# Feed-forward of a decoder layer: the last two chunks batch by batch, and a batch's norm inside the next batch's visits

### Which function is being tuned?

```python
g = (xf @ gate_w.T) * gate_s          # 512 -> 1408
u = (xf @ up_w.T) * up_s
hdn = silu(g) * u
out = (hdn @ down_w.T) * down_s       # 1408 -> 512
x = layernorm(x + out)                # over the 512 features
```

### Which lines change?

The weights get a second set of buffers (high and low parts, and the two scale columns), used by chunk 9; chunk 10 uses the first. Chunks 9 and 10 are then visited as b0c9, b0c10, b1c9, b1c10 and so on, with both chunks' weights held. Gate/up and down of chunk 10 are transposed one visit and two visits after those of chunk 9: gate/up of chunk 10 in the last visit of chunk 8, where the low part of chunk 9's down weights now precedes the adds, and down of chunk 10 in the first paired visit. Batch b-1's statistics and aggregate stand at the head of VectorE's visit (b, 9), its apply at the head of visit (b, 10); GpSimd takes the inverse deviation ahead of h_lo of visit (b, 9). Batch 3 keeps its statistics between its own adds and its norm at the end. In the paired visits the down projection uses two PSUM banks for all batches.

```diff
-        gu_hi = sb("gu_hi", [P, 2, D], F32R)
-        gu_lo = sb("gu_lo", [P, 2, D], F32R)
-        down_hi = sb("down_hi", [P, D], F32R)
-        down_lo = sb("down_lo", [P, D], F32R)
+        gu_his = sb("gu_hi", [P, 2, 2, D], F32R)
+        gu_los = sb("gu_lo", [P, 2, 2, D], F32R)
+        down_his = sb("down_hi", [P, 2, D], F32R)
+        down_los = sb("down_lo", [P, 2, D], F32R)
...
-        now = sb("now", [P, 2])
+        nows = sb("now", [P, 2, 2])
...
+        LAST = IC - 1
+        PAIRED = 4 * (IC - 2)
+
+        def spare(c):
+
+            return 1 if isinstance(c, int) and c == LAST - 1 else 0
+
         def x_bank(b, k):
 
             return gub[k // 2][k % 2] if b == 0 else trb[k % 2]
 
-        def down_bank(b, t):
-
-            return trb[t - 2] if b < 2 and t >= 2 else dnb[t % 2]
+        def side(v, b):
+
+            return v % 2 if paired(v) else b % 2
+
+        def paired(v):
+
+            return isinstance(v, int) and v >= PAIRED
+
+        def down_bank(v, b, t):
+
+            return trb[t - 2] if b < 2 and t >= 2 and not paired(v) else dnb[t % 2]
...
-        def each_chunk(eng, body):
-
-            body(0, True, False)
-            with eng.Fori(1, IC - 1) as c:
-                body(c, False, False)
-            body(IC - 1, False, True)
+        def each_visit(eng, visit):
+
+            def chunk(c):
+                for b in range(B):
+                    end = isinstance(c, int) and c == IC - 3 and b == B - 1
+                    c1, b1 = (c, b + 1) if b < B - 1 else (c + 1, 0)
+                    visit(c * B + b, c, b, c1, b1, c + 1 if b == 2 else LAST if end else None,
+                          c + 1 if b == 3 else None)
+
+            chunk(0)
+            with eng.Fori(1, IC - 3) as c:
+                chunk(c)
+            chunk(IC - 3)
+            for b in range(B):
+                visit(PAIRED + 2 * b, IC - 2, b, LAST, b, None, LAST if b == 0 else None)
+                visit(PAIRED + 2 * b + 1, LAST, b, IC - 2 if b < B - 1 else None, b + 1, None, None)
...
-            def body(c, first, last):
-                for b in range(B):
-                    low_h(c * B + b, b)
-                    if b == 0 and not last:
-                        scale_down(c + 1)
-                    if last:
-                        norm.inverse_deviation(pool, b, 2 * B + b)
-
-            each_chunk(pool, body)
+            def visit(v, c, b, c1, b1, next_gu, next_down):
+                if isinstance(c, int) and c == IC - 2 and b:
+                    norm.inverse_deviation(pool, b - 1, 2 * B + b - 1)
+                low_h(v, b)
+                if b == 0 and not (isinstance(c, int) and c == LAST):
+                    scale_down(c + 1)
+
+            each_visit(pool, visit)
+            norm.inverse_deviation(pool, B - 1, 3 * B - 1)
...
-                        if not (isinstance(c, int) and c == 0):
+                        if not (isinstance(c, int) and c in (0, LAST)):
...
-                    if b >= 2 or b == 0 and t < 2:
+                    if paired(v):
+                        pe.wait_ge(added, 4 * v + t - 1)
+                    elif b >= 2 or b == 0 and t < 2:
...
+            def visit(v, c, b, c1, b1, next_gu, next_down):
+                first = isinstance(c, int) and c == 0
+                if first and b < B - 1:
+                    pe.wait_ge(xlo_ready, (b + 2) * KT)
+                if next_down is not None:
+                    transpose_down(next_down)
+                if c1 is not None:
+                    gate_up(v + 1, c1, b1, b + 2 if first and b < 2 else None)
+                if first and b < 2:
+                    pe.wait_ge(xlo_ready, (b + 3) * KT)
+                project_down(v, c, b, next_gu)
+
+            each_visit(pe, visit)
...
-                wait(act, down_done, 16 * c)
-                nc.scalar.copy(down_hi[:, :], trb[0]).then_inc(down_hi_ready, 1)
+                if not (isinstance(c, int) and c == LAST - 1):
+                    wait(act, down_done, 16 * (c - 1 if isinstance(c, int) and c == LAST else c))
+                nc.scalar.copy(down_his[:, spare(c), :], trb[0]).then_inc(down_hi_ready, 1)
...
+            def visit(v, c, b, c1, b1, next_gu, next_down):
+                if isinstance(c, int) and c == 0 and b < 2:
+                    high_x(b + 2)
+                if c1 is not None:
+                    tanh(v + 1, c1, b1)
+                if next_gu is not None and next_down is None:
+                    high_gu(next_gu)
+                if c1 is not None:
+                    high_h(v + 1, b1)
+                if next_down is not None:
+                    high_down(next_down)
+                    if next_gu is not None:
+                        high_gu(next_gu)
+
+            each_visit(act, visit)
...
+            def finish(b):
+                dve.wait_ge(norm.stats_ready, 2 * B + b + 1)
+                norm.aggregate(b)
+
+            def visit(v, c, b, c1, b1, next_gu, next_down):
+                first, before_last = isinstance(c, int) and c == 0, isinstance(c, int) and c == IC - 2
+                if first and b == 0:
+                    norm.apply(dve, B - 1, 0, 2 * B - 1)
+                if first and b < 2:
+                    low_x(b + 2)
+                if paired(v) and b:
+                    if before_last:
+                        dve.wait_ge(added, 4 * v)
+                        norm.statistics(b - 1, b - 1)
+                        finish(b - 1)
+                    else:
+                        norm.apply(dve, b - 1, b - 1, 2 * B + b - 1)
+                if next_down is not None:
+                    take_scales(next_down)
+                if c1 is not None:
+                    inner(v + 1, c1, b1)
+                if next_down is not None and next_gu is not None:
+                    low_down(next_down)
+                add_out(v, b, next_gu, c1 is None)
+                if next_down is not None and next_gu is None:
+                    low_down(next_down)
+                if c1 is None:
+                    finish(b)
+                    norm.apply(dve, b, b, 2 * B + b)
+
+            each_visit(dve, visit)
```

More of the change, by code:

```diff
@@ L1504, in low_h @@
                 pool.wait_ge(h_hi_ready, v + 1)
-                nc.gpsimd.tensor_tensor(h_lo[:, b % 2, :], h[:, b % 2, :], h_hi[:, b % 2, :].bitcast(F32),
+                nc.gpsimd.tensor_tensor(h_lo[:, side(v, b), :], h[:, side(v, b), :], h_hi[:, side(v, b), :].bitcast(F32),
                                         ALU.subtract).then_inc(h_lo_ready, 1)
@@ L1559, in gate_up @@
                     for k in range(KT):
-                        mm = mm3(pe, gub[b % 2][w],
-                                 (gu_hi[:, w, k * P:(k + 1) * P], gu_lo[:, w, k * P:(k + 1) * P]),
+                        mm = mm3(pe, gub[side(v, b)][w],
+                                 (gu_his[:, spare(c), w, k * P:(k + 1) * P], gu_los[:, spare(c), w, k * P:(k + 1) * P]),
                                  (xT_hi[:, k, b * T:(b + 1) * T], xT_lo[:, k, b * T:(b + 1) * T]), k == 0, k == KT - 1)
@@ L1575, in project_down @@
                     s = slice(t * P, (t + 1) * P)
-                    mm3(pe, down_bank(b, t), (h_hi[:, b % 2, s], h_lo[:, b % 2, s]), (down_hi[:, :], down_lo[:, :]),
+                    mm3(pe, down_bank(v, b, t), (h_hi[:, side(v, b), s], h_lo[:, side(v, b), s]),
+                        (down_his[:, spare(c), :], down_los[:, spare(c), :]),
                         True, True).then_inc(down_done, 1)
@@ L1621, in high_gu @@
                     act.wait_ge(guT_done, 2 * c + w + 1)
-                    nc.scalar.copy(gu_hi[:, w, :], trb[w]).then_inc(gu_hi_ready, 1)
+                    nc.scalar.copy(gu_his[:, spare(c), w, :], trb[w]).then_inc(gu_hi_ready, 1)
             def high_down(c):
                 act.wait_ge(downT_done, c + 1)
-                wait(act, down_done, 16 * c)
-                nc.scalar.copy(down_hi[:, :], trb[0]).then_inc(down_hi_ready, 1)
+                if not (isinstance(c, int) and c == LAST - 1):
+                    wait(act, down_done, 16 * (c - 1 if isinstance(c, int) and c == LAST else c))
+                nc.scalar.copy(down_his[:, spare(c), :], trb[0]).then_inc(down_hi_ready, 1)
             def tanh(v, c, b):
@@ L1632, in tanh @@
                 wait(act, scale_now, c + 1)
-                nc.scalar.activation(h[:, b % 2, :], gub[b % 2][0], ACT.Tanh, scale=now[:, 0:1])\
+                nc.scalar.activation(h[:, side(v, b), :], gub[side(v, b)][0], ACT.Tanh, scale=nows[:, spare(c), 0:1])\
                     .then_inc(tanh_ready, 1)
@@ L1638, in high_h @@
                 wait(act, down_done, 4 * (v - 1))
-                nc.scalar.copy(h_hi[:, b % 2, :], h[:, b % 2, :]).then_inc(h_hi_ready, 1)
+                nc.scalar.copy(h_hi[:, side(v, b), :], h[:, side(v, b), :]).then_inc(h_hi_ready, 1)
             def high_x(b):
@@ L1673, in low_gu @@
                     dve.wait_ge(gu_hi_ready, 2 * c + w + 1)
```

(22 more changed lines are left out.)

### What does the profiler show before the change?

One profiled execution on the slowest core, in us unless ns is written; L12 is line 12 of the kernel. 1 busy time (PEld: TensorE's weight loads), 2 busy tenths in 40 slices (PEclk: granted clock), 3 DMA queues, 4 the chain that ended last, 5 costly groups with the idle time before them and its releaser, 6 DMA issues. The chain is left out here.

```text
span 2120.7 us, 31692 instructions
## 1 busy us (share of the span) xinstructions
PE 2029.0 (96%) x11828; PEld 1451.4 (68%) x11828; DVE 1383.0 (65%) x2227; ACT 780.3 (37%) x1916; POOL 512.4 (24%) x566
## 2 busy tenths in 40 slices
PE   7899999999999999999999969999999789999996
PEld 5787777877777777777877744343433377777774
DVE  4566666666566666566666649999999355555557
ACT  2323232332323223232232314888888621121110
POOL 3123142151242143142332221222211011111111
PEclk9999999999999999999999977999999999999998
DMA  4000100101001001001000001111010000000002
GB/s 159 1 1 11 36 1 11 35 11 35 1 11 35 1 11 35 1 11 36 1 11 1 1 4 24 24 28 27 24 30 12 18 28 15 30 15 30 15 15 80
DMA packets 58439, 46.48 MB, mean 22 GB/s; under 512 B 14416, under 2 KB 47184, under 8 KB 58320
## 3 DMA queue, kind: packets, MB, share of 16 engines
q1 hardware_dynamic: 58320, 44.85, 7.1%
HBM read 32.78 MB, written 4.19 MB: 17 GB/s over the span
## 5 line engine op out<-in xcount | busy, mean ns | idle before, releaser
L1323 DVE TENSOR_REDUCE x_nm<-x_ps 128x1 f32<-128x512 f32 x512 | 322.1, 682 | 26.4 <-PE x_ps L1132 23.0
L1300 ACT ACTIVATE x_prob<-x_ps 128x512 f32<-128x512 f32 x512 | 278.6, 604 | 63.6 <-PE x_ps L1154 63.1
L65 PE MATMUL a_ps<-a_vg_hi,a_xT_lo 128*128 128x512 f32 x512 | 210.7, 412 | 1.9 <-DVE a_vg_lo L859 1.9
L67 PE MATMUL a_ps<-a_vg_hi,a_xT_hi 128*128 128x512 f32 x512 | 201.2, 393 | 0.0
L66 PE MATMUL a_ps<-a_vg_lo,a_xT_hi 128*128 128x512 f32 x512 | 200.5, 392 | 0.0
L1132 PE MATMUL x_ps<-x_ks,x_qs 64*128 64x512 f32 x512 | 196.4, 476 | 2.6 <-DVE x_nm L1323 1.5
L1154 PE MATMUL x_ps<-x_qs,x_ks 64*128 64x512 f32 x512 | 185.4, 452 | 4.5 <-ACT x_prob L1300 4.4
L1132 PEld LDWEIGHTS x_ps<-x_ks,x_qs 64*128 64x128 f32 x512 | 83.8, 193 | 132.8 <-DVE x_nm L1323 82.8
L65 PE MATMUL a_ps<-a_xT_hi,a_qks_lo 128*128 128x512 f32 x384 | 157.5, 410 | 2.1 <-DVE a_xT_lo L714 2.1
L735 DVE SCALAR_TENSOR_TENSOR a_gate<-a_gate,a_ps 128x256 f32<-128x256 f32 x128 | 51.9, 406 | 158.5 <-ACT a_gate L643 158.5
L67 PE MATMUL a_ps<-a_xT_hi,a_qks_hi 128*128 128x512 f32 x384 | 150.9, 393 | 0.0
(11 more groups left out here) (172 smaller groups left out, 4478.1 us busy)
## 6 DMA issues: line engine op xcount, KB each, us to landing
a_raw_vg<-in_L_attn_Wv_dram SPq DMA_DIRECT2D x8, 512.0 KB, 4.6
a_raw_vg<-in_L_attn_Wg_dram SPq DMA_DIRECT2D x8, 512.0 KB, 6.4
a_raw_qks<-in_L_attn_Wo_dram SPq DMA_DIRECT2D x8, 512.0 KB, 3.5
out_dram<-acc SPq DMA_DIRECT2D x8, 512.0 KB, 3.1
x_ks<-x_ks SPq DMA_DIRECT2D x30, 128.0 KB, 2.3
x_xrows<-acc SPq DMA_DIRECT2D x13, 256.0 KB, 2.8
acc<-in_x_dram SPq DMA_DIRECT2D x3, 1024.0 KB, 9.9
f_raw_down<-in_L_ffn_down_w_dram SPq DMA_DIRECT2D x11, 256.0 KB, 2.8
```

The lines of the kernel that those rows point to most:

```text
L65: pe.matmul(out, w_lo, x_hi, start=start, stop=False)
L67: return pe.matmul(out, w_hi, x_hi, start=False, stop=stop)
L1300: nc.scalar.activation(prob[:, s % 4, par, :], score_bank(q, s, par), ACT.Exp, scale=X_SCALE).then_inc(exp_done[par], 1)
L1323: nc.vector.tensor_reduce(nm[:, q % 2, i % 4, par, i // 4:i // 4 + 1], max_bank(u, q, i, par), AX.X, ALU.max, negate=True).then_inc(max_re ...
```

### What were the times without the change?

| | |
|---|---|
| median of 3 runs | 2120.73 us (2118.53 to 2121.41) |
| the profiled execution: own time, span | 2122.47 us, 2120.7 us |
| busy over the span: PE, DVE, ACT, POOL | 96%, 65%, 37%, 24% |
| PE busy in 2040 to 2060, 2090 to 2100, 2100 to 2112 us | 19.84, 6.83, 6.35 us |
| granted clock in the same three stretches | 1.00, 0.73, 0.66 |
| DVE busy in the same three stretches | 11.38, 8.00, 9.87 us |
| last stretch, mean of one: add, first and second product of inner | 683, 683, 752 ns |
| h_hi, down_hi, down_lo, inverse deviation (second operation) | 622, 588, 691, 1006 ns |
| one matmul start to the next in gate/up at clock 1.00 | 0.23 us |

### What was expected?

TensorE was taken to bound the feed-forward until about 2083 us, then VectorE the last chunk; 8.8 and 0.6 us gained (-9.4) plus 5.5 given back made -3.9, so 2116.8 us, 8 in 10 between 2112.5 and 2120.8.

### Did it help?

The edit hardly moved the run time (-0.16%).

| | before | after |
|---|---|---|
| median, 20 runs each | 2120.21 us (2117.45 to 2122.57) | 2116.68 us (2115.05 to 2119.39) |
| ratio | | 0.9984, 95% interval 0.9977 to 0.9991 |
| span of the profiled execution | 2120.7 us | 2116.5 us |
| PE, DVE, ACT, POOL busy | 2029.0, 1383.0, 780.3, 512.4 us | 2027.0, 1380.9, 780.8, 513.0 us |

The change gains 3.5 us; 2116.8 was forecast. From there the last gate/up starts 64.97 us later before and 70.24 after, and the end lies 99.2 us later before and 94.9 after.

The account below looks back on a forecast made before the run.

Parts of the forecast that it names:

- VectorE, and not GpSimd's queue, sets the end: Last chunk before the change: the norm stretches VectorE's visit to about 10.8 us against TensorE's 8.2, so TensorE starves.
- that long apply: Tail after the change: apply of batch 2 taken at the old kernel's length, ending at 12.9 us after the last gate/up starts.
- The gain of the tail: From the start of the last gate/up to the end: 25.5 us in place of 34.3, a gain of 8.8.
- The gap at the last visit of chunk 8: Chunk 10's transposes wait for down_lo of chunk 9: a gap of 2.2 us, 2.4 with the queue behind it.
- The clock: Behind the gap at chunk 8's last visit the clock halves: perhaps 1.6 us more, even odds or better, counted as 1.1.
- The wait for h_lo behind the deviation: Paired visits: h_lo follows the deviation on GpSimd, so down starts 0.9 us late; 1.8 for the two earlier visits.
- The two banks: Down projection in the paired visits: bank waits give back 0.2 us.
- The sum: Whole kernel: -9.4 us gained and 5.5 given back make -3.9 us.
- TensorE's idle time at 2083 us: Just ahead of the last gate/up in the old kernel: 0.6 us of TensorE's idle time is gained.

### Why was the prediction right, and which steps missed?

**The main cause.** In the kernel before, VectorE set the end of the last chunk, since every visit there held a whole norm, about 10.8 us of VectorE against 8.2 us of TensorE. With the norm of batches 0 to 2 left out the old kernel took 2109.3 us in place of 2120.6, and TensorE's idle time ahead of the down matmuls fell from 9.0 to 0.6 us. The change spreads that norm, in two parts, over visits in which VectorE has time. The tail from the start of the last gate/up to the end fell from 34.26 to 24.65 us, by 9.6 us. The change gave 5.3 us back ahead of that gate/up, and 4.3 us are left by the traces, 3.5 by the medians. With the three waits that it had made taken out the changed kernel took 2108.2 us, 8.5 less than as it stands (7.6 by the trace): the change could have gained nearly the whole price of the norm and lost two thirds of it to waits of its own making.

**VectorE, and not GpSimd's queue, sets the end.** It was forecast from the long visits, although the profile puts the longest wait, 5.0 us, down to h_lo, which stood behind the inverse deviation in GpSimd's queue. The waits for h_lo were in fact 7.9 of the 9.0 us, as those of 0.57 and 2.33 us, marked "issue", also end 0.1 us behind h_lo. With h_lo ahead of the inverse deviation in the old kernel TensorE idled 8.6 us for VectorE's adds in place of 9.0 for all, so the reading holds. But that swap alone brought 2117.5 us, as much as the whole change within the measurement's uncertainty. The prediction didn't see why: the apply on VectorE ran beside h_lo on GpSimd and took 2.85 to 2.87 us for four tiles in place of 1.92, once in each of three batches, 2.8 us of the old path. It carried that long apply over into the forecast of the tail (2.9 us), where it measured 1.91. The gain of the tail was put at 8.8 us and measured 9.6: the apply was 1.0 us shorter and the adds behind it came 0.4 sooner, but the adds ahead of it ended 10.6 us behind the start of the last gate/up, where 10.0 was forecast.

**Pairing alone.** With the chunks in pairs but each norm whole behind its own adds the kernel took 2120.6 us, as before the change. Its tail was as short as the changed kernel's (24.6 us), but the last gate/up started 3.9 us later. So the pairs alone shorten the tail and lose as much ahead of it, and the 3.5 us come with the norm split over two visits. How much of that is the shorter visit and how much the apply away from h_lo the run doesn't tell; 1.6 of its 3.9 us were a stretch at half clock.

**The gap at the last visit of chunk 8.** There TensorE's transposes for chunk 10 wait for the low part of chunk 9's down weights. Forecast as 2.2 us, 2.4 with the queue behind it, from the chain inner, cast of h, cast and subtraction of the down weights; it measured 2.16 and 2.36: right.

**The clock: missed.** A fall to half behind that gap was given even odds or better and 1.1 us of the sum. It stayed at 1.00. The step that failed was to take the fall behind a gap of 2.33 us at the old kernel's end as a guide for one of 2.16 us. The length of the gap doesn't decide it: with each norm whole in the paired visits TensorE had three gaps of 1.95 us, and the clock fell behind one of them and cost 1.6 us there. That is also the price that was forecast. What decides whether it comes stays open, so as far as the runs show it was chance that it didn't.

**The wait for h_lo behind the deviation.** In the changed kernel GpSimd takes the inverse deviation ahead of h_lo, and TensorE waits for h_lo. Put at 0.9 us a batch; the gate/up stretches show 1.05 (6.52 against 5.47). With h_lo first in the changed kernel the time was 2113.0 us, and its trace 3.3 us shorter for the three of them.

**The two banks: missed by size.** The waits of the down projection for its two PSUM banks were put at 0.2 us in all. Every paired down stretch took 3.16 to 3.22 us in place of 2.80, 2.3 us ahead of the last gate/up and 1.5 more than the old kernel lost there. VectorE's first add stands behind the second product of inner and ends 1.6 us behind the first down matmul (2051.94 to 2053.56 us in the first paired visit of chunk 10); with two banks the third tile waits for that add and starts 1.67 us behind the first, where 1.4 is the full pace. With four banks the changed kernel took 2115.1 us, and its trace was 2.1 us shorter.

**The sum.** Forecast were -8.8 us for the tail, -0.6 for TensorE's idle time at 2083 us and +5.5 given back, -3.9 in all; the traces show -9.6, -0.7 and +6.0, -4.3 in all. The match is closer than its terms, and that is luck: the banks cost 1.3 us more than forecast and the waits for h_lo 0.3 more, against 1.1 us for a fall of the clock that didn't come and 0.8 us more of gain in the tail.

### What carries over to other kernels?

Where one engine's work per step exceeds the bottleneck's only in the last steps, first split that work over steps that have room, and then go through every queue that it now stands in: here the order of two operations on GpSimd cost 3.3 us, two PSUM banks 2.1, and one weight preparation placed behind the products 2.2 to 2.4, of the 12.0 us that the changed kernel gains by its trace without the three. Before a large reordering, look in the rows for an operation whose longest instance is far above its median (538 and 1495 ns here); swapping its neighbour on another engine may bring as much as the reordering. And don't read the waits as gains: without the waits for GpSimd (7.9 us, the longest 5.0) TensorE idled 8.6 us for VectorE's adds, and most of what that swap gained, 2.8 of 3.8 us by the trace, came from the faster apply.

### What did the runs show of the hardware that was not expected?

**VectorE and GpSimd beside each other.** An apply (float32, 128x512, SBUF to SBUF, two scalars per partition) takes 0.54 us alone and 1.48 to 1.50 us where it starts 0.07 us behind GpSimd's subtraction of two SBUF tiles in the old kernel, while that subtraction keeps its 1.26 to 1.30 us. It then ends 0.28 us behind the subtraction, in all three cases. VectorE's adds, with one input in PSUM, take 0.68 to 0.69 us beside the same subtraction, and no longer than elsewhere. The Trainium skill says in "GPSIMD Engine Reference", section "Key points", that GpSimd "shares its SBUF interfaces with VectorE", in contention with VectorE's instructions in a 2-port mode or with two SBUF inputs, and in "VectorE: DVE Perf Modes", section "Mode 2×_2P", that a float32 tensor_scalar from SBUF can run in the 2-port mode. On the contention these traces agree: all 16 applies take 541 to 549 ns once h_lo is moved away from them. In which mode they ran no run here shows.

**The clock and gaps.** The length of TensorE's gap alone doesn't tell whether the clock falls. At the old kernel's end it fell behind 2.33 us; in the changed kernel it stayed at 1.00 behind 2.16 us, and in the old kernel with h_lo first it stayed at 1.00 behind 3.42 us and fell behind 4.55 us. In the kernel with pairs and each norm whole it fell behind one gap of 1.95 us and stayed at 1.00 behind two others of the same length. The windows of the old kernel with h_lo first:

```profile
2095.00:2100.00 5.00, 2.86 (x11) 1.43 (x9) 3.79 (x10) 0.00 (x0) 1.69 (x3) 1.00 0.01 4
2100.00:2105.00 5.00, 2.21 (x5) 1.82 (x6) 4.24 (x8) 0.00 (x0) 0.19 (x1) 0.78 0.56 210
```
